# Two graph layers on one core: layer 2 with another release of its mask slots, other places for its first masks, and a last group finished tile by tile

## The chip, the cores and the metric

One core of a Trainium2 chip runs the whole program. The metric is device time in microseconds (us); the kernel before took 715.73 us, the median of 3 runs (715.26 to 716.4).

## The reference

There are N = 5000 nodes with F = 128 features. `adj` is a 5000 x 5000 matrix of zeros and ones (about 0.3% ones), `y` gives each node one of 16 classes.

```
h = relu(layernorm(x))
A = adj * (y @ y.T)                       # edges between nodes of one class
x = x + 0.9 * (A / rowsum(A)) @ h + 0.1 * h0          # layer 1
h = relu(layernorm(x))
Wh = h @ W;  f1 = Wh @ a1;  f2 = Wh @ a2
e = leaky_relu(f1 + f2.T, 0.2)                        # 5000 x 5000
att = softmax(where(adj > 0, e, -9e15))
x = x + relu(att @ Wh)                                # layer 2
```

## The kernel before, in words

The engines run programs of their own: TensorE (PE) the products, ScalarE (ACT) activations and copies, VectorE (DVE) elementwise work and reductions, GpSimd (POOL) the loads of `adj`, SyncE (SP) the other transfers. Each engine works its instructions off in program order; semaphores tie them to each other.

**Tiles.** The nodes are cut into 40 blocks of 125 (`NT`), four blocks (`T`) making one of 10 `GROUPS`. Layer 1 takes about the first 314 us: PE transposes pieces of `adj`, ACT copies them as 8-bit codes into `mask`, DVE picks out the edges of one class, and PE multiplies them with `h`. Half of `mask` is stored to memory and fetched back in layer 2, by SP.

**Layer 2, the idea.** exp(leaky_relu(f1 + f2)) is a product of a row factor and a column factor, one pair where f1 + f2 is positive and one where it is negative. So an edge goes into one of two masks, `mpos` or `mneg`, the column factors (`bwc`, `dwc`) are multiplied into the features `xm`, and the row factors (`ac`, `cc`) into the sums when ACT copies them out.

**Layer 2, the masks.** One turn q of 10 makes the output of one group of 500 nodes. It goes over 10 quads c, each of four blocks of source nodes. For a quad, `compare` writes into one of two slots of `above` whether f1 + f2 is positive: in turn 0 ACT does all four blocks, in later turns ACT does three and DVE one. Then DVE makes `mpos` (`positive`, L1101) and `mneg` (`negative`, L1109) in one of five slots (`M_SLOTS`). `compare` of quad n waits until `positive` of quad n - 2 is done (`mp_set`); `positive` of quad n waits until PE has used quad n - 5 (`m_used`).

**Layer 2, PE's turn** (L566 to L592). For each quad PE waits for both masks and runs 32 products of 258 columns: four output tiles t, four blocks j, two masks. Tile t owns two of the eight banks `ps`. After quad 9 each tile is done (`tile_done`), and ACT copies its two banks out (`evacuate`, L780), which counts `evac`; the first products of tile t in the next turn wait for that. ACT evacuates turn q - 1 in turn q behind the compares of quads 0 to 2. At the end of its turn PE itself waits for its last product, and only then counts `m_used` for quad 9:

```python
                    else:
                        pe.wait_ge(tile_done, q * T + T)
                        pe.sem_inc(m_used, 1)
```

**Between the layers.** ACT compares quads 0 and 1 while the last group goes through layer norm and projection. DVE takes the largest f2 and the largest |Wh| (`pm`), PE transposes them, DVE reduces (L1143) and scales (L1144), PE spreads the result, DVE copies it to `gm` (L1146). From `gm` follow the exponentials on ACT (L813, L814) and the column factors on DVE (L1160, L1161). Then group after group of features is scaled on DVE (`scale_features`, L1171; group 4 on ACT, L763), cast on ACT (`hi_features`, L771) and completed on DVE (`low_features`, L1179), which counts `xm_set`; PE's turn 0 waits for group c before quad c. In this loop DVE and ACT also make the masks of quads 2 to 9 of turn 0.

**The end.** After turn 9 ACT evacuates all four tiles, then runs `edgeless` (L789) and `divide` (L796), first for tiles 0 to 2 and then for tile 3 (`TAIL`); DVE's steps L1275 to L1291 go in the same two parts, and SP stores the result.

Of the kernel before, what the change touches and what calls it, by code (L numbers as in the profile page):

```python
# [33 lines left out]
ACT = mybir.ActivationFunctionType  # L34
# [9 lines left out]
P = 128  # L44
# [3 lines left out]
GROUPS = 10  # L48
GR = N // GROUPS
T = 4  # L50
RB = GR // T
CODE = P - RB
NT = GROUPS * T
GW = GR
# [30 lines left out]
QUADS = GROUPS  # L85
QUAD_W = T * GW
C_SLOTS, M_SLOTS = 2, 5
SLOT_W = QUAD_W + 4
EARLY_QUADS = 3
ACT_K = T - 1  # L90
TAIL = (range(0, T - 1), range(T - 1, T))
F1 = F + 1
# [64 lines left out]
def graph_layers(nc, x, adj, h0, y, w, a1, a2, out, spill, f1_dram):  # L157
    with ExitStack() as ctx:
# [32 lines left out]
        xm = hm[:, :, 0:4 * F1].rearrange("p k (m h c) -> p k m h c", m=2, h=2)  # L191
# [24 lines left out]
        mpos = at(12920, M_SLOTS * SLOT_W // 4, F8).rearrange("p (s c) -> p s c", s=M_SLOTS)  # L216
        mneg = at(15425, M_SLOTS * SLOT_W // 4, F8).rearrange("p (s c) -> p s c", s=M_SLOTS)
# [5 lines left out]
        bcol, dcol, bwc, dwc, sc, ac, cc = (at(20096 + NT * i, NT) for i in range(7))  # L223
# [22 lines left out]
        acc_b = ps[:, :, 0:2 * F1].rearrange("p (t m) c -> p t m c", m=2)  # L246
# [31 lines left out]
        row_set, ac_set, bw_set = sem("row_set"), sem("ac_set"), sem("bw_set")  # L278
        zx_act, zx_dve, zx_hi, xm_set = sem("zx_act"), sem("zx_dve"), sem("zx_hi"), sem("xm_set")
        reloaded, above_act = sem("reloaded"), sem("above_act")  # L280
        mp_set, mn_set, m_used = sem("mp_set"), sem("mn_set"), sem("m_used")
        tile_done, evac, fin = sem("tile_done"), sem("evac"), sem("fin")
# [166 lines left out]
        def _(pe):  # L449
# [113 lines left out]
            mean_wh()  # L563


            def turn(q, first=False):  # L566
                for c in range(QUADS):
                    if first:
                        pe.wait_ge(xm_set, c + 1)
                    pe.wait_ge(mp_set, q * QUADS + (c + 1))  # L570
                    pe.wait_ge(mn_set, q * QUADS + (c + 1))
                    for t in range(T):
                        if first and c == 0 and t == 1:
                            pe.wait_ge(mw_set, 1)
                        if first and c == 0 and t == T - 1:
                            pe.wait_ge(f1t_set, 2)
                        if c == 0 and not first:
                            pe.wait_ge(evac, q * T + (t + 1 - T))
                        for j in range(T):
                            k = T * c + j  # L580
                            for m, src in enumerate((mpos, mneg)):
                                last = nc.tensor.matmul(  # L582
                                    acc_b[:, t, m, :], src[:, c % M_SLOTS, j * GW + t * RB:j * GW + t * RB + P],
                                    xm[:, k, m].rearrange("p h c -> p (h c)"),
                                    start=(k == 0), stop=(k == NT - 1))
                        if c == QUADS - 1:
                            last.then_inc(tile_done, 1)
                    if c < QUADS - 1:
                        last.then_inc(m_used, 1)
                    else:  # L590
                        pe.wait_ge(tile_done, q * T + T)
                        pe.sem_inc(m_used, 1)  # L592

            pe.wait_ge(none_left, 2)
            for q in range(GROUPS):
                turn(q, first=q == 0)

        @block.scalar
        def _(act):
# [80 lines left out]
            def collect(p, banks):  # L680

                act.wait_ge(wh_raw, p + 1)
                nc.scalar.copy(wh[:, dsn(p * T, T), :].rearrange("p (b t) c -> p b t c", b=2),
                               banks[:, :, 0:2 * (F + 2)].rearrange("p b (t c) -> p b t c", t=2)
                               ).then_inc(wh_out, 1)
# [23 lines left out]
            for s in range(STEPS):  # L709
                octet(s)  # L710
                c = 3 + s // 2
# [17 lines left out]
            act.wait_ge(f1t_raw, 1)  # L729
            nc.scalar.copy(f1t[0][0:EARLY, :], ps[0:EARLY, 2, 0:P]).then_inc(f1t_set, 1)  # L730

            def compare(q, c, ks):

                n = q * QUADS + c
                if n >= C_SLOTS:
                    act.wait_ge(mp_set, n - C_SLOTS + 1)
                for j in ks:
                    k = c * T + j
                    last = nc.scalar.activation(above[:, c % C_SLOTS, j, :],  # L739
                                                f1b[:, q % HALF * GW:(q % HALF + 1) * GW], ACT.Relu,  # L740
                                                bias=sf2[:, k:k + 1], scale=SIGN_SCALE, saturate=False)
                last.then_inc(above_act, 1)

            deviation(GROUPS - 1)

# [5 lines left out]
            relu_h(GROUPS - 1, ps[:, 0:2, :])  # L751
            compare(0, 1, range(T))
            collect(GROUPS - 1, ps[:, 2:4, :])

            def hi_features(c):

# [57 lines left out]
            nc.scalar.activation(dcol, f2c, ACT.Exp, bias=sm[:, 1:2], scale=SLOPE).then_inc(bd_set, 1)  # L814
            act.wait_ge(f1t_raw, 2)
            nc.scalar.copy(f1t[1][0:NT - EARLY, :], ps[0:NT - EARLY, 6, 0:P]).then_inc(f1t_set, 1)
            compare(0, 2, range(T))
            act.wait_ge(f12_set, 2)
            for c in range(GROUPS):
                hi_features(c)  # L820
                if c == 0:
                    act.wait_ge(row_set, 2)
                    nc.scalar.activation(ac, ac, ACT.Exp).then_inc(ac_set, 1)
                    nc.scalar.activation(cc, cc, ACT.Exp).then_inc(ac_set, 1)
                elif c + 2 < QUADS:
                    compare(0, c + 2, range(T))
            for q in range(1, GROUPS):
                turn(q)
# [6 lines left out]
        def _(dve):  # L835
# [245 lines left out]
            def compare(q, c, ks):  # L1081

                n = q * QUADS + c
                if n >= C_SLOTS:
                    dve.wait_ge(mp_set, n - C_SLOTS + 1)
                for j in ks:
                    k = c * T + j
                    last = nc.vector.tensor_scalar(above[:, c % C_SLOTS, j, :],  # L1088
                                                   f1b[:, q % HALF * GW:(q % HALF + 1) * GW],
                                                   nf2[:, k:k + 1], 2.0, ALU.is_gt, ALU.mult, saturate=False)  # L1090
                chain(last)
# [4 lines left out]
            def positive(q, c):  # L1096
                n = q * QUADS + c
                dve.wait_ge(above_act, n + 1)
                if n >= M_SLOTS:
                    dve.wait_ge(m_used, n - M_SLOTS + 1)  # L1100
                nc.vector.scalar_tensor_tensor(  # L1101
                    mpos[:, c % M_SLOTS, 0:QUAD_W].bitcast(I32), edges(q, c), edge_bits.bitcast(I32),
                    above[:, c % C_SLOTS].rearrange("p k c -> p (k c)").bitcast(I32),
                    ALU.bitwise_and, ALU.bitwise_and).then_inc(mp_set, 1)

            def negative(q, c):
                n = q * QUADS + c
                dve.wait_ge(mp_set, n + 1)
                nc.vector.scalar_tensor_tensor(  # L1109
                    mneg[:, c % M_SLOTS, 0:QUAD_W].bitcast(I32), edges(q, c), edge_bits.bitcast(I32),  # L1110
                    mpos[:, c % M_SLOTS, 0:QUAD_W].bitcast(I32),
                    ALU.bitwise_and, ALU.bitwise_xor).then_inc(mn_set, 1)
# [26 lines left out]
            nc.vector.memset(ones2, 1.0).then_inc(ones2_set, 1)  # L1139
            dve.wait_ge(top_set, GROUPS)  # L1140
            nc.vector.tensor_reduce(pm[:, 1:2], top, AX.X, ALU.max).then_inc(pm_set, 1)
            dve.wait_ge(pm_raw, 1)
            chain(nc.vector.tensor_reduce(gt, ps[0:2, 4, 0:P], AX.X, ALU.max))  # L1143
            nc.vector.tensor_scalar(dg, ident[0:2, 0:2], gt, None, ALU.mult).then_inc(dg_set, 1)  # L1144
            dve.wait_ge(gm_raw, 1)
            chain(nc.vector.tensor_copy(gm, ps[:, 5, 0:2]))  # L1146

# [7 lines left out]
            chain(nc.vector.tensor_scalar(sc, f1c, gm[:, 0:1], None, ALU.add))  # L1155
            nc.vector.tensor_scalar(ac, sc, 1.0 - SLOPE, 0.0, ALU.mult, ALU.min).then_inc(row_set, 1)
            nc.vector.tensor_scalar(cc, sc, SLOPE - 1.0, 0.0, ALU.mult, ALU.min).then_inc(row_set, 1)
            positive(0, 2)
            dve.wait_ge(bd_set, 2)
            nc.vector.tensor_scalar(bwc, bcol, sm[:, 3:4], B_SCALE, ALU.mult, ALU.mult)  # L1160
            nc.vector.tensor_scalar(dwc, dcol, sm[:, 3:4], B_SCALE, ALU.mult, ALU.mult).then_inc(bw_set, 1)  # L1161
# [76 lines left out]
            def turn(q, back=False):  # L1238
                if back:
                    dve.wait_ge(reloaded, q * 16 - 16 * (HALF - 1))  # L1240
                dve.wait_ge(f1_in, q * 16 + 16)
                for c in range(QUADS):
                    compare(q, c, range(ACT_K, T))
                    positive(q, c)
                    if 2 * c in RESULT:
                        RESULT[2 * c](q - 1)
                    negative(q, c)
                    if 2 * c + 1 in RESULT:
                        RESULT[2 * c + 1](q - 1)
# [3 lines left out]
            chain(nc.vector.tensor_reduce(hs1, hsum, AX.X, ALU.add))  # L1253
            chain(nc.vector.tensor_scalar(hs1, hs1, 1.0 / N, None, ALU.mult))
            nc.vector.tensor_scalar(hsb, ident[:], 0.0, hs1, ALU.mult, ALU.add).then_inc(hsb_set, 1)
            negative(0, 2)
            dve.wait_ge(mean_raw, 1)
            nc.vector.tensor_scalar(mw, ps[:, 2, 0:F], sm[:, 3:4], None, ALU.mult).then_inc(mw_set, 1)
            low_features(0)
# [1 line left out]
            for c in range(1, GROUPS):  # L1261
                low_features(c)
                scale_features(c + 1)
                if c + 2 < QUADS:
                    positive(0, c + 2)
                    negative(0, c + 2)
            dve.wait_ge(xm_set, GROUPS)
            dve.sem_inc(stage_free, 1)
            for q in range(1, GROUPS):
# [46 lines left out]
```

## Time and profile before

| what | value |
|---|---|
| median of 3 runs | 715.73 us |
| the profiled execution, its own time | 715.84 us |
| its span | 713.9 us |
| mean granted PE clock | 0.978 |
| PE busy | 651.1 us (91%) |
| ACT busy | 502.2 us (70%) |
| DVE busy | 466.5 us (65%) |

A busy PE counts from the start of a product to its modelled end, so overlapping products count once. "Idle before" is the time in which the engine did nothing ahead of an instruction, with the event that ended it. Layer 2's turn 0 starts at 339.64 us of the span and turn 1 at 380.16.

### The profile page before, as it was taken

How to read it: one execution, taken by the hardware profiler on the slowest of the kernel's cores; microseconds unless marked ns; L12 is line 12 of the kernel's file. 1: busy time of each engine (PE TensorE's matmuls, PEld its weight loads, DVE VectorE, ACT ScalarE, POOL GpSimd, SP SyncE). 2: the span in 40 equal slices, each digit the busy share in tenths (PEclk: the TensorE clock that was granted, in tenths of full speed). 3: DMA queues.
4: the chain of work that ended last, by engine and by line, in shares of the span. 5: the costliest groups of instructions: out<-in, count | busy, mean ns of one | idle time of the engine just before them, and what ended most of it. 6: DMA issues, size and time to landing. Idle time of an engine off the chain costs nothing.

```text
span 713.9 us, 15831 instructions
## 1 busy us (share of the span) xinstructions
PE 651.1 (91%) x6530; PEld 573.0 (80%) x6530; DVE 466.5 (65%) x1054; ACT 502.2 (70%) x813; POOL 119.0 (17%) x182
## 2 busy tenths in 40 slices
PE   0589999999999999952999999999999999999994
PEld 0469899999998899942787888888888888888884
DVE  6667686676676765866798756565656565647452
ACT  3698787877877787755879585757576766666633
POOL 3907014435353442000000000000000000000000
PEclk9999999999999999995899999999999999999998
DMA  9999999999999999611022404040420000000000
GB/s 185 112 108 144 169 144 182 167 146 167 160 163 167 145 127 112 74 30 44 1 70 92 158 2 159 2 159 1 158 61 16 1 16 1 15 2 16 1 15 15
DMA packets 36827, 62.57 MB, mean 88 GB/s; under 512 B 9919, under 2 KB 30321, under 8 KB 35476
## 3 DMA queue, kind: packets, MB, share of 16 engines
q0 software_dynamic: 12800, 25.01, 35.0%
q1 hardware_dynamic: 22918, 36.00, 14.8%
q8 instruction: 52, 0.85, 0.5%
q10 hardware_dynamic: 1038, 0.56, 0.4%
q14 instruction: 19, 0.16, 0.1%
HBM read 121.15 MB, written 15.40 MB: 191 GB/s over the span
## 4 chain that ended last, share of the span: by engine, by line
PE 74%; DMA 9%; DVE 8%; ACT 6%; issue 2%; POOL 0%; ACTq 0%; DVEq 0%
PE ps L582 45%; PE ps L513 18%; PE ps L497 9%; DMA arena<-in_adj_dram 4%; DMA arena<-in_L_gnn_h_dram 2%; ACT arena L739 2%; ACT mask L697 1%; DMA arena<-class_code 1%; DVE arena L1179 1%; PE ps L529 1%; DVE arena L1171 1%; ACT arena L649 1%; DMA class_code<-mask 1%; DVE stage L1171 1%; DVE arena L1101 1%
## 5 line engine op out<-in xcount | busy, mean ns | idle before, releaser
L582 PE MATMUL ps<-arena 128*128 128x258 f16 x3200 | 361.3, 274 | 5.5 <-PE ps L582 2.4
L582 PEld LDWEIGHTS ps<-arena 128*128 128x128 fp8e5 x3200 | 312.0, 98 | 54.9 <-issue 7.8
L697 ACT ACTIVATE mask<-ps 128x1000 fp8e5<-128x1000 f32 x200 | 199.0, 1008 | 44.9 <-PE ps L497 43.1
L513 PE MATMUL ps<-arena 128*128 128x257 f16 x1600 | 210.2, 274 | 1.8 <-DVE arena L1039 1.5
L739 ACT ACTIVATE arena<-arena 128x500 fp8e5<-128x500 f32 x310 | 192.4, 700 | 14.4 <-DVE arena L1101 14.4
L1039 DVE TENSOR_SCALAR arena<-mask 128x1000 fp8e5<-128x1000 uint8 x200 | 138.8, 695 | 79.4 <-ACT mask L697 76.5
L513 PEld LDWEIGHTS ps<-arena 128*128 128x128 fp8e5 x1600 | 147.7, 97 | 20.6 <-DVE arena L1039 2.4
L1101 DVE SCALAR_TENSOR_TENSOR arena<-mask,const,arena 128x500 int32<-128x500 int32 x100 | 73.9, 739 | 121.8 <-ACT arena L739 68.9
L497 PE MATMUL ps<-arena 128*128 128x125 fp8e5 x1400 | 107.1, 220 | 11.6 <-DMA arena<-class_code 6.8
L423 POOL DMA_DIRECT2D arena<-in_adj_dram x140 | 93.7, 676 | 118.0 <-PE ps L497 107.1
L497 PEld LDWEIGHTS ps<-arena 128*128 128x128 fp8e5 x1400 | 92.2, 99 | 18.5 <-DMA arena<-class_code 6.9
L780 ACT ACTIVATE stage<-ps,arena 128x258 f32<-128x258 f32 x40 | 19.0, 475 | 87.9 <-PE ps L582 87.0
L1109 DVE SCALAR_TENSOR_TENSOR arena<-mask,const,arena 128x500 int32<-128x500 int32 x100 | 73.8, 738 | 2.2
L1088 DVE TENSOR_SCALAR arena<-arena 128x500 fp8e5<-128x500 f32 x90 | 42.5, 472 | 0.2 <-DVE arena L1179 0.2
L796 ACT ACTIVATE stage<-stage,rec 128x128 f32<-128x128 f32 x40 | 12.9, 391 | 11.3 <-DVE stage L1219 10.1
L780 ACT ACTIVATE arena<-ps,arena 128x258 f32<-128x258 f32 x40 | 18.7, 468 | 0.0
L430 POOL TENSOR_TENSOR arena<-arena 128x512 f32<-128x512 f32 x5 | 6.4, 1273 | 56.9 <-ACT arena L668 56.9
L672 ACT ACTIVATE inv<-mv,const 128x4 f32<-128x4 f32 x10 | 3.0, 298 | 17.5 <-DVE mv L986 17.5
L924 DVE TENSOR_SCALAR arena<-xs,mv,inv 128x128 f32<-128x128 f32 x52 | 15.2, 340 | 0.0
L497 PE MATMUL ps<-arena,mask 128*128 128x125 fp8e5 x200 | 15.1, 218 | 0.0
L522 PE MATMUL ps<-ident,arena 128*128 128x128 f32 x40 | 6.6, 290 | 8.7 <-DVE arena L924 8.7
L497 PEld LDWEIGHTS ps<-arena,mask 128*128 128x128 fp8e5 x200 | 13.0, 98 | 0.9 <-ACT mask L697 0.2
(143 smaller groups left out, 287.9 us busy)
## 6 DMA issues: line engine op xcount, KB each, us to landing
mask_spill<-mask SPq DMA_DIRECT2D x20, 625.0 KB, 10.3
mask<-mask_spill SPq DMA_DIRECT2D x5, 2500.0 KB, 9.8
arena<-in_adj_dram POOLq DMA_DIRECT2D x35, 327.7 KB, 23.8
arena<-in_adj_dram POOLq DMA_DIRECT2D x35, 219.2 KB, 21.8
arena<-f_row SPq DMA_DIRECT2D x10, 250.0 KB, 6.3
xs<-in_x_dram SPq DMA_DIRECT2D x9, 256.0 KB, 5.9
arena<-in_L_gnn_h_dram SPq DMA_DIRECT2D x9, 256.0 KB
out_dram<-xs SPq DMA_DIRECT2D x10, 224.0 KB
```

The costliest lines, as they stand in the source:

```text
L423: pool.dma_start(block_of(u)[lo:hi, c0:c1], adj[u * RB + lo:u * RB + hi, c0:c1]).then_inc(landed(u)[0][piece], 16)
L497: last = nc.tensor.matmul(banks[:, i // 4, i % 4 * RB:(i % 4 + 1) * RB], block_of(u)[:, c:c + P], pick[:, g % 2, t * RB:(t + 1) * RB], sta ...
L513: last = nc.tensor.matmul(acc_a(u), gbuf[:, s % 4, i, :], hm[:, k, 0:F + F1], start=(k == 0), stop=(k == NT - 1))
L582: last = nc.tensor.matmul(acc_b[:, t, m, :], src[:, c % M_SLOTS, j * GW + t * RB:j * GW + t * RB + P], xm[:, k, m].rearrange("p h c -> p ( ...
L697: nc.scalar.activation(mask[:, g % HALF, o * KS:(o + 1) * KS, t * RB:(t + 1) * RB].rearrange("p (b k) c -> p b k c", b=2), banks_of(("octe ...
L739: last = nc.scalar.activation(above[:, c % C_SLOTS, j, :], f1b[:, q % HALF * GW:(q % HALF + 1) * GW], ACT.Relu, bias=sf2[:, k:k + 1], scal ...
L780: last = nc.scalar.activation(raw[m][:, t].rearrange("p h c -> p (h c)"), acc_b[:, t, m, :], ACT.Copy, scale=factor[:, dsn(g4 + t, 1)])
L924: last = nc.vector.tensor_scalar(dst[:, t, :], one(xs, k), mv[:, dsn(k, 1), 0], inv[:, dsn(k, 1)], ALU.subtract, ALU.mult)
L1039: nc.vector.tensor_scalar(gbuf[:, s % 4, :, 0:RB], mask[:, g % HALF, o * KS:(o + 1) * KS, t * RB:(t + 1) * RB].bitcast(U8), float(SAME_COD ...
L1088: last = nc.vector.tensor_scalar(above[:, c % C_SLOTS, j, :], f1b[:, q % HALF * GW:(q % HALF + 1) * GW], nf2[:, k:k + 1], 2.0, ALU.is_gt, ...
L1101: nc.vector.scalar_tensor_tensor(mpos[:, c % M_SLOTS, 0:QUAD_W].bitcast(I32), edges(q, c), edge_bits.bitcast(I32), above[:, c % C_SLOTS].r ...
L1109: nc.vector.scalar_tensor_tensor(mneg[:, c % M_SLOTS, 0:QUAD_W].bitcast(I32), edges(q, c), edge_bits.bitcast(I32), mpos[:, c % M_SLOTS, 0: ...
```

## The change

Four edits.

- PE no longer waits for its own last product at the end of a turn. `m_used` counts only quads 0 to 8 of a turn; for a slot last used by quad 9, DVE's `positive` waits for `tile_done` of that turn.
- On ACT, the compares of quad 2 and of two blocks of quad 3 of turn 0 move ahead of the exponentials that need `gm`; quad 3's other two blocks stand where all four of quad 3 stood. The exponentials of the row factors (L823, L824) move ahead of the first cast.
- On DVE, `positive(0, 2)` moves ahead of L1143 and `negative(0, 2)` behind L1144. In the loop over the groups the masks of quad c + 1 instead of c + 2 follow the scaling of group c + 1, so quads 3 to 9 come one pass later.
- In turn 9, PE takes quads 0 to 5 as before; then it waits for the masks of quads 6 to 9 and goes tile by tile, 32 products each, through these four quads.

```diff
-EARLY_QUADS = 3
+LAST_QUADS = 4
...
+            def scatter(t, c):
+                for j in range(T):
+                    k = T * c + j
+                    for m, src in enumerate((mpos, mneg)):
+                        last = nc.tensor.matmul(...)
+                if c == QUADS - 1:
+                    last.then_inc(tile_done, 1)
+                return last
+
+            def turn(q):
+                together = QUADS if q < GROUPS - 1 else QUADS - LAST_QUADS
                 for c in range(QUADS):
...
                     pe.wait_ge(mp_set, q * QUADS + (c + 1))
                     pe.wait_ge(mn_set, q * QUADS + (c + 1))
+                    if c >= together:
+                        continue
                     for t in range(T):
...
-                        if c == 0 and not first:
+                        if c == 0 and q:
                             pe.wait_ge(evac, q * T + (t + 1 - T))
...
+                        last = scatter(t, c)
                     if c < QUADS - 1:
                         last.then_inc(m_used, 1)
-                    else:
-                        pe.wait_ge(tile_done, q * T + T)
-                        pe.sem_inc(m_used, 1)
+                for t in range(T):
+                    for c in range(together, QUADS):
+                        scatter(t, c)
...
             compare(0, 1, range(T))
             collect(GROUPS - 1, ps[:, 2:4, :])
+            compare(0, 2, range(T))
+            compare(0, 3, range(2), last_ks=False)
...
-            compare(0, 2, range(T))
+            act.wait_ge(row_set, 2)
+            nc.scalar.activation(ac, ac, ACT.Exp).then_inc(ac_set, 1)
+            nc.scalar.activation(cc, cc, ACT.Exp).then_inc(ac_set, 1)
             act.wait_ge(f12_set, 2)
             for c in range(GROUPS):
                 hi_features(c)
-                if c == 0:
-                    act.wait_ge(row_set, 2)
-                    nc.scalar.activation(ac, ac, ACT.Exp).then_inc(ac_set, 1)
-                    nc.scalar.activation(cc, cc, ACT.Exp).then_inc(ac_set, 1)
-                elif c + 2 < QUADS:
+                if c == 1:
+                    compare(0, 3, range(2, T))
+                if 2 <= c < QUADS - 2:
                     compare(0, c + 2, range(T))
...
                 if n >= M_SLOTS:
-                    dve.wait_ge(m_used, n - M_SLOTS + 1)
+                    before, b = (n - M_SLOTS) // QUADS, (n - M_SLOTS) % QUADS
+                    if b == QUADS - 1:
+                        dve.wait_ge(tile_done, (before + 1) * T)
+                    else:
+                        dve.wait_ge(m_used, before * (QUADS - 1) + b + 1)
...
             nc.vector.tensor_reduce(pm[:, 1:2], top, AX.X, ALU.max).then_inc(pm_set, 1)
+            positive(0, 2)
             dve.wait_ge(pm_raw, 1)
             chain(nc.vector.tensor_reduce(gt, ps[0:2, 4, 0:P], AX.X, ALU.max))
             nc.vector.tensor_scalar(dg, ident[0:2, 0:2], gt, None, ALU.mult).then_inc(dg_set, 1)
+            negative(0, 2)
             dve.wait_ge(gm_raw, 1)
...
-            positive(0, 2)
             dve.wait_ge(bd_set, 2)
...
-            negative(0, 2)
             dve.wait_ge(mean_raw, 1)
...
             for c in range(1, GROUPS):
                 low_features(c)
                 scale_features(c + 1)
-                if c + 2 < QUADS:
-                    positive(0, c + 2)
-                    negative(0, c + 2)
+                if 3 <= c + 1 < QUADS:
+                    positive(0, c + 1)
+                    negative(0, c + 1)
```

## Rows read from the trace of the kernel before

**Rows 1.** The page, chain that ended last: shares of the span by engine.

```profile
PE 74%; DMA 9%; DVE 8%; ACT 6%; issue 2%; POOL 0%; ACTq 0%; DVEq 0%
```

**Rows 2.** The chain in order of time: start us, us, what.

```profile
380.16 35.82 PE ps L582 x320
416.27 35.82 PE ps L582 x320
...
669.02 34.92 PE ps L582 x312
```

**Rows 3.** The page, costliest groups: busy, mean ns of one, idle before, releaser.

```profile
L582 PE MATMUL ps<-arena 128*128 128x258 f16 x3200 | 361.3, 274 | 5.5 <-PE ps L582 2.4
```

**Rows 4.** Waits of PE from 380 us on: us in total, times, longest us.

```profile
PE ps L582 <- PE ps L582: 2.4, 8, 0.3
```

**Rows 5.** Timeline of ACT around the end of turn 2: start us, us, instruction, idle before.

```profile
449.90 0.47 ACT L780 ACTIVATE arena<-ps,arena 128x258 f32<-128x258 f32 x1
...
451.22 0.48 ACT L780 ACTIVATE stage<-ps,arena 128x258 f32<-128x258 f32 x1
...
452.11 0.47 ACT L780 ACTIVATE stage<-ps,arena 128x258 f32<-128x258 f32 x1
```

**Rows 6.** Timeline of all engines between the layers, 325 to 347 us.

```profile
325.89 0.57 ACT L683 COPY arena<-ps 128x520 f32<-128x520 f32 x1
...
329.34 0.28 DVE L1143 TENSOR_REDUCE arena<-ps 2x1 f32<-2x128 f32 x1 [0.55 <-PE ps L554]
...
330.61 0.16 DVE L1146 COPY arena<-ps 128x2 f32<-128x2 f32 x1 [0.74 <-PE ps L557]
...
331.65 2.51 ACT L739 ACTIVATE arena<-arena 128x500 fp8e5<-128x500 f32 x4
...
334.20 0.74 DVE L1101 SCALAR_TENSOR_TENSOR arena<-mask,const,arena 128x500 int32<-128x500 int32 x1 [2.19 <-ACT arena L739]
334.85 0.24 DVE L1160 TENSOR_SCALAR arena<-arena 128x40 f32<-128x40 f32 x1
...
339.64 12.63 PE L582 MATMUL ps<-arena 128*128 128x258 f16 x89 [1.63 <-issue]
...
344.36 1.06 ACT L771 CAST arena<-stage 128x1032 f16<-128x1032 f32 x1
...
345.73 1.23 DVE L1179 TENSOR_TENSOR arena<-stage,arena 128x1032 f16<-128x1032 f32 x1
```

**Rows 7.** Timeline of all engines in turn 0, from 352 us to turn 1.

```profile
355.15 1.23 DVE L1179 TENSOR_TENSOR arena<-stage,arena 128x1032 f16<-128x1032 f32 x1 [1.93 <-ACT arena L771]
...
371.48 1.30 DVE L1171 TENSOR_TENSOR arena<-arena 128x516 f32<-128x516 f32 x2
...
372.81 1.06 ACT L771 CAST arena<-arena 128x1032 f16<-128x1032 f32 x1 [2.72 <-DVE arena L1171]
373.77 5.52 ACT L739 ACTIVATE arena<-arena 128x500 fp8e5<-128x500 f32 x9
373.90 1.23 DVE L1179 TENSOR_TENSOR arena<-arena 128x1032 f16<-128x1032 f32 x1 [1.13 <-ACT arena L771]
...
379.20 0.46 ACT L780 ACTIVATE stage<-ps,arena 128x258 f32<-128x258 f32 x1
...
380.16 20.10 PE L582 MATMUL ps<-arena 128*128 128x258 f16 x179 [1.23 <-ACT arena L780]
```

**Rows 8.** Busy time by window: PE, PEld, DVE, ACT, POOL, granted clock, DMA.

```profile
344.80:345.00 0.20, 0.20 (x3) 0.13 (x2) 0.20 (x1) 0.20 (x1) 0.00 (x0) 0.57 0.00 0
```

**Rows 9.** Timeline of all engines in turn 9: the last mask.

```profile
688.39 0.73 DVE L1109 SCALAR_TENSOR_TENSOR arena<-mask,const,arena 128x500 int32<-128x500 int32 x1
```

**Rows 10.** Timeline of all engines at the end, from 704.84 us.

```profile
704.84 0.97 DVE L1275 TENSOR_TENSOR stage<-stage,arena 128x774 f32<-128x774 f32 x1 [15.71 <-ACT arena L780]
...
706.64 0.98 ACT L789 ACTIVATE arena<-arena,den 128x128 f32<-128x128 f32 x3 [0.94 <-DVE den L1277]
...
707.73 0.56 DVE L1284 TENSOR_TENSOR stage<-stage,arena 128x384 f32<-128x384 f32 x1 [0.45 <-ACT arena L789]
```

More of the change, by code:

```diff
@@ L563, in _ @@
             mean_wh()
-            def turn(q, first=False):
+            def scatter(t, c):
+                for j in range(T):
+                    k = T * c + j
+                    for m, src in enumerate((mpos, mneg)):
+                        last = nc.tensor.matmul(
+                            acc_b[:, t, m, :], src[:, c % M_SLOTS, j * GW + t * RB:j * GW + t * RB + P],
+                            xm[:, k, m].rearrange("p h c -> p (h c)"),
+                            start=(k == 0), stop=(k == NT - 1))
+                if c == QUADS - 1:
[3 more added lines that the diff above has]
+                together = QUADS if q < GROUPS - 1 else QUADS - LAST_QUADS
                 for c in range(QUADS):
-                    if first:
+                    if q == 0:
                         pe.wait_ge(xm_set, c + 1)
@@ L571, in turn @@
                     pe.wait_ge(mn_set, q * QUADS + (c + 1))
+                    if c >= together:
+                        continue
                     for t in range(T):
-                        if first and c == 0 and t == 1:
+                        if q == 0 and c == 0 and t == 1:
                             pe.wait_ge(mw_set, 1)
-                        if first and c == 0 and t == T - 1:
+                        if q == 0 and c == 0 and t == T - 1:
                             pe.wait_ge(f1t_set, 2)
-                        if c == 0 and not first:
+                        if c == 0 and q:
                             pe.wait_ge(evac, q * T + (t + 1 - T))
[L579 to L587, printed above, removed]
+                        last = scatter(t, c)
                     if c < QUADS - 1:
                         last.then_inc(m_used, 1)
-                    else:
-                        pe.wait_ge(tile_done, q * T + T)
-                        pe.sem_inc(m_used, 1)
+                for t in range(T):
+                    for c in range(together, QUADS):
+                        scatter(t, c)
             pe.wait_ge(none_left, 2)
             for q in range(GROUPS):
-                turn(q, first=q == 0)
+                turn(q)
         @block.scalar
@@ L730, in _, with compare @@
             nc.scalar.copy(f1t[0][0:EARLY, :], ps[0:EARLY, 2, 0:P]).then_inc(f1t_set, 1)
-            def compare(q, c, ks):
+            def compare(q, c, ks, last_ks=True):
                 n = q * QUADS + c
@@ L741, in compare @@
                                                 bias=sf2[:, k:k + 1], scale=SIGN_SCALE, saturate=False)
-                last.then_inc(above_act, 1)
+                if last_ks:
+                    last.then_inc(above_act, 1)
             deviation(GROUPS - 1)
```

## The prediction

> **What bounds the kernel now.** I read the chain of waits first. Its shares by engine say that PE carries 74% of the span [rows 1]; in order of time, its last part is PE alone, one piece of 320 products per turn from 380.16 us to the end of turn 9 [rows 2]. So in turns 1 to 9 a microsecond counts if PE loses it, and work of ACT or DVE counts only where PE waits for it. The waits of PE from 380 us on show what PE loses there: eight waits of 0.3 us for its own earlier products [rows 4]. No row has PE waiting for a mask in these turns. Then I read the timeline of all engines between the layers, because there PE has little to do and the chain runs through ACT and DVE: the reader is to look for the longest idle time in brackets on the engine that the others wait for [rows 6], and to follow it through turn 0 to the start of turn 1 [rows 7]. Last comes the timeline behind the last product, where the order of ACT's instructions decides [rows 10].
>
> **Turn ends.** The eight turns 1 to 8 start 36.11 us apart: (669.02 - 380.16) / 8 [rows 2]. What would they take without the pause? ACT's copies of tiles 2 and 3 at the end of turn 2 start 0.89 us apart, as the tiles become ready [rows 5]; a tile is 8 products, so the pace is 0.111 us a product, and 320 of them take 35.65 us. The pause costs 36.11 - 35.65 = 0.46 us. That is more than the 0.3 us of the idle rows [rows 4], because the last product of a turn lasts 274 ns [rows 3], while in the stream the next one would have begun after 111 ns: the wait lays bare 0.16 us of overlap as well. Take the wait away, and what is late next? The first products of the next turn's tile t wait for the copy of tile t. Tile 0's second copy ends at 450.37 (449.90 + 0.47), 1.7 us before the last product ends at about 452.09; tile 3's copies start at 452.11 and need some 0.9 us, and PE wants that bank 2.7 us (three tiles of 0.89) into the turn [rows 5]. So nothing takes the wait's place. On DVE the new wait stands before `positive` of quad 4; behind it queue that quad's `negative`, results and later masks, as before, and it ends when the same last tile ends. I take 8 x 0.46 = 3.7 us. The lower end is zero, if the stream needs a break there anyway; the idle rows give 8 x 0.3 = 2.4.
>
> The Trainium skill, "Perfetto Trace Analysis", section "Tensor Engine Instruction (MATMUL, LD_WEIGHTS)", says that the end of a product in a profile is estimated from its size. By that the 0.3 us of idle time hangs on a modelled end; starts are recorded. The start-to-start reckoning above rests on starts alone and gives 3.7 us; the idle rows would give 2.4.
>
> **Between the layers.** DVE waits 2.19 us for ACT's four compares of quad 2, which ACT could begin only at 331.65, behind the exponentials; then `positive(0, 2)` holds up the column factors by another 0.65 us, from 334.20 to L1160 at 334.85 [rows 6]. All features of turn 0 come after that. After the change ACT makes these compares behind its copy at 325.89: that ends at 326.46, four compares take 2.5 us as in the row at 331.65, so they end at about 328.9, and quad 3's first two at about 330.1, before ACT has to run the exponentials (behind L1146 of 330.61). ACT waited there, so on ACT this is free. On DVE `positive` runs from 328.9 to 329.6, and L1143, which began at 329.34, begins about 0.3 us later. `negative`, 0.74 us, lies in the 0.74 us in which DVE waited for PE before L1146 [rows 6]. If that cover were short, its price is the part that sticks out, at most 0.74. So the column factors come 2.19 + 0.65 - 0.3 = 2.5 us earlier, and with them group 0's features and PE's start of turn 0, 339.64 before, 337.1 after. The row factors' exponentials, some 0.5 us, now precede the first cast, in time in which ACT waits for the first scaling.
>
> In turn 0 the loop keeps its work: per group a subtraction, a scaling, two masks. Only the first passes have fewer masks. Group 2's subtraction began at 345.73, behind quad 3's masks, though its cast had ended at 345.42 (344.36 + 1.06) [rows 6]; with those masks a pass later it gains 0.3 more, 2.8 in all. The one place where ACT is the late one, group 4, shifts along, since the masks that ACT's later compares wait for are done in time [rows 7]. The last scaling (371.48) and cast (372.81) come 2.8 us earlier.
>
> Then the start of turn 1. PE was not its bound: it idled 1.23 us and waited for ACT's copy of tile 0, which began at 379.20, because ACT first had to make nine compares of turn 1, 5.52 us, behind the last cast [rows 7]. All this follows the last cast, so turn 1 starts 2.8 us earlier, at 377.4. Is PE done by then? The last group's features come 2.8 us earlier too, behind the last masks (373.90 + 1.23 - 2.8 = 372.3 against 375.1) [rows 7], and one quad is 32 x 0.111 = 3.6 us: 375.9. The term is 2.8 us. Its bounds: 2.0, if the two masks on DVE stretch the maximum's chain by all that they last, 0.74 + 0.65, instead of 0.3; and 3.2, if they cost nothing.
>
> **The last turn.** Tile by tile PE has the same 320 products. It starts tile by tile after quad 5, 6 x 3.57 = 21.4 us into the turn, at 690.4 on the old clock; the last mask, which it now waits for there, was done at 689.12 (688.39 + 0.73) [rows 9]. The margin is 1.3 us; without it PE would wait by what is missing. Tiles 0 to 2 now end 10.7, 7.1 and 3.6 us before the last product. DVE's sums for them, which began at 704.84, the end of the last product, hide behind PE. But the end does not come earlier by all of that: ACT copies all four tiles before its first `edgeless`, so the last tile's copies stand before it. `edgeless` began at 706.64 after 0.94 us of idle time, spent waiting for DVE [rows 10]. This idle time is what goes; DVE's L1284 at 707.73 waits for `edgeless`, and the rest follows in order. The term is 0.94 us, between 0 and that.
>
> **The sum.** 3.7 + 2.8 + 0.9 = 7.4 us. The profiled execution took 715.84 us, 1.9 of them around its span of 713.9, and stands 0.1 above the median of 715.73: 715.84 - 7.4 = 708.4. Its own range is 707.4 to 709.3.
>
> **Rivals.**
> - *Only the idle rows come back* at the turn ends: 2.4 for 3.7, so 709.7. For it speaks the view of waits [rows 4], against it the starts [rows 2, 5].
> - *A new pause at the turn ends*, by the copies of the tiles or by the new wait on DVE: no gain there, 708.4 + 3.7 = 712.1; then the edit doesn't do what it says. Against it: tile 0 is copied 1.7 us ahead [rows 5].
> - *The gain between the layers is lost in turn 0*, to the masks that now come later, or to PE, of whose 375.9 only 1.5 us are free before 377.4: 708.4 + 2.8 = 711.2 at most. For it speaks how tight DVE's passes are; against it that nothing is added to a pass.
> - *Slower: PE's clock rises later in turn 0.* In the row at 344.80 the granted clock goes from 0.5 to 1.0 of full speed, 1.2 to 2.4 GHz [rows 8], 5.3 us after PE started turn 0 at 339.64, out of idle time [rows 6]. At the lower level a product takes twice as long (about 0.215 us for 0.111), so each us of a later rise costs PE 0.48 us. If it rises 5.3 us after the start again, or at 344.9 again, PE has the time; it becomes the bound from 9 us after its start on, and eats the whole 7.4 us at some 15 us later, 24 us after its start. Beyond 27 it makes the kernel slower by over 0.2%, at 717.2 and up. Against it speaks that PE has a backlog of products from its start on, as before. The Trainium skill, "TensorE: Matmul & The Clock Gate", section "What's actually happening", says that the moment of the rise isn't tied to the first product; no row here shows two starts to compare.
>
> **How the numbers follow.** Chances: the forecast 0.66, only the idle rows 0.12, a new pause 0.07, the gain between the layers lost 0.10, the clock 0.03, and 0.02 for no change at all by causes that cancel. The predicted time is the likeliest, 708.4. The range 707.0 to 711.4 holds the forecast, the first rival and the third, with bounds of the second term, and leaves out about 0.15. Differences under 0.2%, 1.4 us, can hardly be told from none. Every case but the last two is faster by more: 0.95 faster, 0.02 the same, 0.03 slower.
>
> **What would show it.** Starts of turns 1 to 9 are 35.65 us apart, and no wait of PE for itself is left. DVE's 2.19 us of idle time before 334.20 is gone, and L1160 comes at about 332.3; turn 0 starts near 337.1 and turn 1 near 377.4, still behind ACT's copy. In turn 9 PE has no pause before its last four tiles. The first `edgeless` of the end starts some 0.9 us behind the last product instead of 1.8. The prediction is wrong if turn starts stay 36.1 us apart, if turn 1 starts at 380, or if turn 9 gets longer.

## The result, and the profile after

The changed kernel takes 707.8 us (median of 4 runs, 707.56 to 707.93), 0.9892 of the time before (95% interval 0.9879 to 0.9904). The forecast was 708.4 us with a range of 707.0 to 711.4. In the profiled executions the span went from 713.9 to 705.9 us, by 8.0, and the traces split this into four terms:

| where | before | after | term | forecast |
|---|---|---|---|---|
| start of ACT's first compares of layer 2 | 320.41 | 320.25 | 0.16 | none |
| from there to the start of turn 1 | 59.75 | 56.74 | 3.01 | 2.8 |
| turns 1 to 9, first product's start to last product's end | 324.68 | 320.99 | 3.69 | 3.7 |
| from the last product's end to the end of the span | 9.06 | 7.92 | 1.14 | 0.94 |

The first term is layer 1, which the edits don't touch and which ends some tenths earlier or later in every trace; so places are compared below from ACT's first compares on.

The chain of the changed kernel in order of time (start us, us, what) answers to [rows 2]. Where the kernel before had nine pieces with a break between each two, there is one piece of 2880 products. Without the last one's 274 ns that is (320.99 - 0.27) / 2879 = 0.1114 us from start to start, or 35.65 us a turn.

```profile
376.99 320.99 PE ps L571 x2880
```

PE's waits in layer 2 from 372 us on (us in total, times, longest us) answer to [rows 4]: the eight waits for itself are gone, and one wait for ACT's copy at the start of turn 1 is left.

```profile
PE ps L571 <- ACT arena L791: 1.0, 1, 1.0
```

Between the layers (timeline, all engines; answers to [rows 6]) `positive` at 328.76 and `negative` at 329.86 lie around L1159 and L1160, the reduction and the scaling that were L1143 and L1144. The wait of 2.19 us is gone: L1176, which was L1160, follows the row factors at once.

```profile
320.25 2.50 ACT L747 ACTIVATE arena<-arena 128x500 fp8e5<-128x500 f32 x4
...
328.76 0.74 DVE L1116 SCALAR_TENSOR_TENSOR arena<-mask,const,arena 128x500 int32<-128x500 int32 x1
...
329.41 0.27 DVE L1159 TENSOR_REDUCE arena<-ps 2x1 f32<-2x128 f32 x1
...
329.86 0.72 DVE L1124 SCALAR_TENSOR_TENSOR arena<-mask,const,arena 128x500 int32<-128x500 int32 x1
...
330.67 0.16 DVE L1163 COPY arena<-ps 128x2 f32<-128x2 f32 x1
...
331.99 0.24 DVE L1176 TENSOR_SCALAR arena<-arena 128x40 f32<-128x40 f32 x1
...
336.78 13.47 PE L571 MATMUL ps<-arena 128*128 128x258 f16 x100 [1.63 <-issue]
...
342.60 1.23 DVE L1195 TENSOR_TENSOR arena<-stage,arena 128x1032 f16<-128x1032 f32 x1 [1.13 <-ACT arena L782]
```

The kernel before has its first compares at 320.41:

```profile
320.41 2.50 ACT L739 ACTIVATE arena<-arena 128x500 fp8e5<-128x500 f32 x4
```

The end of turn 0 (timeline, answers to [rows 7]): cast, nine compares, copy, and PE behind the copy, in the same order.

```profile
369.63 1.06 ACT L782 CAST arena<-arena 128x1032 f16<-128x1032 f32 x1 [2.72 <-DVE arena L1187]
...
370.60 5.52 ACT L747 ACTIVATE arena<-arena 128x500 fp8e5<-128x500 f32 x9
...
376.03 0.46 ACT L791 ACTIVATE stage<-ps,arena 128x258 f32<-128x258 f32 x1
...
376.99 5.17 PE L571 MATMUL ps<-arena 128*128 128x258 f16 x45 [1.03 <-ACT arena L791]
```

The end (timeline, answers to [rows 9, 10]; the last product ends at 376.99 + 320.99 = 697.98). The last mask is done at 682.27, and PE's one piece shows no pause before the last four tiles. DVE's sums for tiles 0 to 2 now start at 695.32, and `edgeless` (L800) starts right behind tile 3's second copy.

```profile
681.54 0.73 DVE L1124 SCALAR_TENSOR_TENSOR arena<-mask,const,arena 128x500 int32<-128x500 int32 x1
...
695.32 0.97 DVE L1290 TENSOR_TENSOR stage<-stage,arena 128x774 f32<-128x774 f32 x1 [13.04 <-ACT arena L791]
...
698.38 0.47 ACT L791 ACTIVATE arena<-ps,arena 128x258 f32<-128x258 f32 x1
698.74 0.97 ACT L800 ACTIVATE arena<-arena,den 128x128 f32<-128x128 f32 x3
699.81 0.56 DVE L1299 TENSOR_TENSOR stage<-stage,arena 128x384 f32<-128x384 f32 x1 [2.06 <-ACT arena L800]
700.29 0.42 DVE L1290 TENSOR_TENSOR stage<-stage,arena 128x258 f32<-128x258 f32 x1
```

### The profile page after: what moved, and what is told of

It reads as the page before. It is cut to its first block, busy times and chain, and to the rows that moved or that the text cites. A ratio compares the mean times of both kernels' runs of the same rounds, so it can differ in the third digit from the quotient of the medians.

```text
span 705.9 us, 15821 instructions
## 1 busy us (share of the span) xinstructions
PE 650.2 (92%) x6530; PEld 573.1 (81%) x6530; DVE 466.4 (66%) x1054; ACT 502.7 (71%) x813; POOL 119.7 (17%) x182
## 4 chain that ended last, share of the span: by engine, by line
PE 75%; DMA 11%; DVE 6%; ACT 5%; issue 1%; POOL 1%; ACTq 0%; DVEq 0%
PE ps L571 47%; PE ps L513 18%; PE ps L497 9%; DMA arena<-in_adj_dram 9%; ACT arena L747 1%; ACT mask L705 1%; DMA arena<-class_code 1%; DVE arena L1195 1%; ACT arena L657 1%; PE ps L529 1%; DMA class_code<-mask 1%; DVE arena L1187 1%; DMA mask<-in_L_gnn_y_dram 1%; ACT arena L782 1%; PE ps L522 1%
```

## The experiments

Times are medians; the ratio with its 95% interval is to the kernel before, run beside it on the same chip. The kernel before took 715.26 to 715.54 us beside the experiments and 715.7 beside the changed kernel, so times of kernels that did not run side by side compare to some 0.4 us; where less counts, the traces decide. Line numbers shift by a few lines from kernel to kernel.

### The turn ends: which part of them cost?

**The wait alone, put back.**

```diff
                 for t in range(T):
                     for c in range(together, QUADS):
                         scatter(t, c)
+                pe.wait_ge(tile_done, q * T + T)
```

> The changed kernel, with PE's wait for its own last product put back at the end of every turn; all else stays. Overlap theory: the wait costs 0.46 us at each of the eight turn ends from 1 to 8, because the last product's 274 ns lie bare and no longer overlap with the next one; 707.8 + 3.7 = 711.5, and turns start 36.11 us apart. Idle-row rival: only the 0.3 us of idle time that the view of waits shows, 707.8 + 2.4 = 710.2. Rival that the turn ends hardly matter and the gain came from elsewhere: 707.8.

709.71 us, 0.992 (0.9907 to 0.9934): 1.9 us slower than the changed kernel, half of what was expected and below the rival too. In the chain (start us, us, what; first two and last of nine pieces) the turns start (663.50 - 376.47) / 8 = 35.88 us apart, 0.23 above 35.65.

```profile
376.47 35.82 PE ps L571 x320
412.34 35.83 PE ps L571 x320
...
663.50 35.83 PE ps L571 x320
```

The reader is to see one more thing: a piece ends at 376.47 + 35.82 = 412.29 and the next starts at 412.34, so nearly no idle time shows, and PE's waits list no wait for itself here, though 0.23 us are lost. Most of the loss is overlap: 0.16 us by the profile's 274 ns and the 111 ns from start to start, against 0.05 of idle time. So the overlap theory is right for its 0.16 us, but most of the 0.3 us of idle time in [rows 4] is not the wait's.

**The wait, 8 products earlier.**

```diff
+                pe.wait_ge(tile_done, q * T + T - 1)
```

> The changed kernel, where PE waits at the end of a turn for the last product of tile 2 instead of tile 3, so 8 products earlier, while tile 3's products still run. Overlap theory: the price comes from the drained pipeline alone, so it is gone: 707.8, turns 35.64 us apart. Rival: any wait of PE at this place costs by itself, by holding back the next turn's weight loads: up to 707.8 + 3.7 = 711.5.

707.85 us, 0.9892 (0.9878 to 0.9905), and one unbroken piece:

```profile
377.03 320.99 PE ps L571 x2880
```

A wait that is met while eight products are still to run costs nothing. What costs is waiting for the last one.

**The wait behind every quad.**

```diff
                     if c < QUADS - 1:
                         last.then_inc(m_used, 1)
+                        pe.wait_ge(m_used, q * (QUADS - 1) + c + 1)
```

> The changed kernel, where PE waits for its own last product behind each quad that counts m_used: 9 places in turns 0 to 8, 6 in turn 9. In turns 1 to 9 these are 78 places. Overlap theory: 78 x 0.46 = 35.9, and up to 9 x 0.46 = 4.1 more in turn 0, where some of it lies in PE's waits for features: 743.7 to 747.8, a turn takes 35.64 + 9 x 0.46 = 39.8 us. Idle-row rival: 78 x 0.3 = 23.4 and up to 2.7 more: 731.2 to 733.9, a turn takes 38.3 us. No reason to expect the granted clock to fall with pauses this short; if it did the time would be far above both.

725.81 us, 1.0142 (1.0128 to 1.0155): 18.0 us for 78 places, 0.23 each, as in the first experiment. Quads start 3.80 us apart instead of 32 x 0.1114 = 3.565. The nine places in turn 0 cost nothing: turn 1 starts 376.16 - 319.43 = 56.73 us behind ACT's first compares, as in the changed kernel (56.74; timeline, then chain).

```profile
319.43 2.50 ACT L748 ACTIVATE arena<-arena 128x500 fp8e5<-128x500 f32 x4
```

```profile
376.16 3.74 PE ps L571 x32
...
651.72 3.75 PE ps L571 x32
655.52 3.75 PE ps L571 x32
```

So the wait's price is settled at 0.23 us. But that of the kernel before was 0.46, and both theories had taken its whole price for the wait's. What else stood there is the second instruction, the increment.

**Wait and increment.** The spare semaphore is read by nobody.

```diff
+        spare = sem("spare")
...
+                pe.wait_ge(tile_done, q * T + T)
+                pe.sem_inc(spare, 1)
```

> The changed kernel, with both instructions put back at the end of every turn: PE's wait for its own last product, and behind it an increment by PE of a semaphore (a spare one that nobody reads). The wait alone was found to cost 0.24 us a turn end (turns start 35.88 us apart), half of the 0.46 of the kernel before. Theory that the increment behind the wait is the other half: turns start 36.11 us apart, 707.8 + 8 x 0.46 = 711.5. Rival, the release of DVE's slot in the kernel before made the difference (m_used there, tile_done here), and the increment is free: 35.88 us, 709.7.

711.53 us, 0.9942 (0.9929 to 0.9954), 3.7 us slower than the changed kernel. Turns start (665.83 - 376.94) / 8 = 36.11 us apart, and the idle time is back: 376.94 + 35.82 = 412.76, next start 413.08.

```profile
376.94 35.82 PE ps L572 x320
413.08 35.82 PE ps L572 x320
...
665.83 35.81 PE ps L572 x320
```

**The increment alone.**

```diff
+        spare = sem("spare")
...
+                pe.sem_inc(spare, 1)
```

> The changed kernel with the increment alone: at the end of every turn PE increments the spare semaphore, without a wait ahead. Theory that an increment costs PE's queue its 0.23 us wherever it stands: turns start 35.87 us apart, 709.7. Rival, it costs only where PE has run dry, behind the wait, and is hidden while products are still queued: 35.64 us, 707.8.

707.61 us, 0.9889 (0.9874 to 0.9905), one unbroken piece again:

```profile
376.89 320.99 PE ps L572 x2880
```

So 0.46 us = 0.23 for the wait for the last product + 0.23 for the increment behind it, and the increment is free without that wait, where PE still has products queued. Not run: another instruction in the increment's place, or the increment behind a wait that is met early.

**This edit in the kernel before.** Only PE's two instructions go, and DVE waits for `tile_done` in place of quad 9's `m_used`; nothing else of the change (PE's half of the edit is shown; DVE's is that of the change).

```diff
                     if c < QUADS - 1:
                         last.then_inc(m_used, 1)
-                    else:
-                        pe.wait_ge(tile_done, q * T + T)
-                        pe.sem_inc(m_used, 1)
```

> The kernel before with one edit alone: PE doesn't wait for its own last product, and DVE waits for tile_done where a slot was last used by quad 9. If the edits add up, 715.7 - 3.7 = 712.0, turns 35.64 us apart, turn 1 starts at 380.2 as before. Idle-row rival: 713.3. If the edits help each other, more than 712.0.

711.83 us, 0.9945 (0.9933 to 0.9958): 3.6 us less than the kernel before beside it (715.43). Turn 1 starts 379.39 - 319.64 = 59.75 us behind ACT's first compares, as in the kernel before, and no break is left (timeline, then chain, which leaves PE 8 products before the end):

```profile
319.64 2.50 ACT L736 ACTIVATE arena<-arena 128x500 fp8e5<-128x500 f32 x4
```

```profile
379.39 320.10 PE ps L582 x2872
```

The edits add up: put back one at a time, PE's two instructions cost 3.7 us (above), the places between the layers 3.0 and the old last turn 1.2 (both below), 7.9 in all, which is the whole gain.

### Between the layers

**All places as before.** ACT's and DVE's work between the layers as in the kernel before, the rest changed (core of the edit):

```diff
-            compare(0, 2, range(T))
-            compare(0, 3, range(2), last_ks=False)
...
-            positive(0, 2)
             dve.wait_ge(pm_raw, 1)
...
+            positive(0, 2)
             dve.wait_ge(bd_set, 2)
...
-                if 3 <= c + 1 < QUADS:
-                    positive(0, c + 1)
-                    negative(0, c + 1)
+                if c + 2 < QUADS:
+                    positive(0, c + 2)
+                    negative(0, c + 2)
```

> The changed kernel with all that lies between the layers in the places of the kernel before (ACT's compares and row factors, DVE's masks of quad 2 and the loop's masks), without PE's wait and with the last turn tile by tile. If the edits add up: turn 1 starts at 380.2 instead of 377.0, 707.8 + 3.0 = 710.8. Rival: part of the 3.2 us by which turn 1 started earlier came from layer 1 and not from this edit (the last chain of layer 1 stood 0.16 us earlier): 710.6 or less.

710.83 us, 0.9937 (0.9925 to 0.995). The idle time is back on DVE (timeline and chain):

```profile
320.20 2.50 ACT L747 ACTIVATE arena<-arena 128x500 fp8e5<-128x500 f32 x4
...
333.99 0.74 DVE L1114 SCALAR_TENSOR_TENSOR arena<-mask,const,arena 128x500 int32<-128x500 int32 x1 [2.18 <-ACT arena L747]
```

```profile
379.96 320.99 PE ps L571 x2880
```

From the first compares to turn 1 it is 379.96 - 320.20 = 59.76 us, as in the kernel before (59.75). The edit is worth 3.0 us. The early compares, the early masks and the row factors' exponentials were put back only together.

**Only the loop as before**, the early compares and masks as changed (the last six lines of that diff alone).

> The changed kernel, where the loop over the groups makes the masks of quad c + 2 again, as before, while the early compares and masks stay. Theory (the 0.3 us that group 2's subtraction gains by the later masks is carried on to turn 1 by ACT's chain through group 4): turn 1 starts some 0.3 us later, at 377.3. Rival, that ACT's and DVE's idle time before group 4 swallows it: 377.0 as in the changed kernel. Second rival, that the later masks cost PE something in turn 0: earlier than 377.0.

708.62 us in a single run, with layer 1 half a us longer (first compares at 320.78), so the time says little and the trace is read.

```profile
320.78 2.50 ACT L747 ACTIVATE arena<-arena 128x500 fp8e5<-128x500 f32 x4
...
342.04 1.06 ACT L782 CAST arena<-stage 128x1032 f16<-128x1032 f32 x1 [1.30 <-DVE stage L1187]
342.69 0.74 DVE L1124 SCALAR_TENSOR_TENSOR arena<-mask,const,arena 128x500 int32<-128x500 int32 x1
...
343.34 1.23 DVE L1195 TENSOR_TENSOR arena<-stage,arena 128x1032 f16<-128x1032 f32 x1
```

```profile
377.78 320.99 PE ps L571 x2880
```

Turn 1 starts 57.00 us behind the first compares, against 56.74: 0.26 us later, near the 0.3 of the theory. Group 2's subtraction (343.34) again stands behind quad 3's masks, though its cast ended at 343.10; it starts 22.56 us behind the first compares, against 22.35 in the changed kernel, and group 4 and the last cast come as much or a little more later (last cast 49.65 against 49.38).

### The end

**Turn 9 in the old order.**

```diff
-LAST_QUADS = 4
+LAST_QUADS = 0
```

> The changed kernel with turn 9 in the order of the other turns (all four tiles of a quad, quad after quad), all else as changed. By the two traces the time from the last product to the end of the span went from 9.06 to 7.92 us: 707.8 + 1.1 = 708.9, the first edgeless 1.8 us behind the last product's end again. Rival: tile by tile also costs PE something in turn 9 (a pause before the last four tiles), then less than 1.1.

708.99 us, 0.9907 (0.9893 to 0.992), 1.2 above the changed kernel. The last product ends at 377.37 + 320.10 + 0.89 (for the last 8 of 2880 products, at which the chain leaves PE) = 698.36, and `edgeless` starts 1.81 us behind, waiting for DVE again. From the first product of turn 1 to there it is 320.99 us, so PE's turn 9 is as long in either order; from there to the end of the span it is 9.04 us, against 7.92.

```profile
377.37 320.10 PE ps L571 x2872
```

```profile
700.17 0.99 ACT L800 ACTIVATE arena<-arena,den 128x128 f32<-128x128 f32 x3 [0.94 <-DVE den L1292]
```

**ACT's order at the end.** If tile 3's copies are what holds back `edgeless`, they should go behind it (core of the edit):

```diff
-            evacuate(GROUPS - 1)
-            for i, tiles in enumerate(TAIL):
-                edgeless(GROUPS - 1, i, tiles)
-                divide(GROUPS - 1, i, tiles)
+            evacuate(GROUPS - 1, TAIL[0])
+            edgeless(GROUPS - 1, 0, TAIL[0])
+            evacuate(GROUPS - 1, TAIL[1])
+            divide(GROUPS - 1, 0, TAIL[0])
+            edgeless(GROUPS - 1, 1, TAIL[1])
+            divide(GROUPS - 1, 1, TAIL[1])
```

> The changed kernel with another order on ACT at the end: copies of tiles 0 to 2, their edgeless, then the copies of tile 3, then divide for tiles 0 to 2 and tile 3's own steps. In the changed kernel edgeless of tiles 0 to 2 starts only at 698.74, behind tile 3's copies, though DVE had made its input at 697.09; DVE's first step for tile 3 then waits in order until 700.29. Theory that this order is what kept back the rest of the gain of the last turn: edgeless runs from 697.1 to 698.1, beside PE's last products, tile 3's copies end at 698.9 and its first DVE step starts at 698.95: 707.8 - 1.3 = 706.5. Rival: the store of the result sets the end, 707.8.

706.41 us, 0.9876 (0.986 to 0.9893), 1.4 less. In the timeline `edgeless` starts ahead of the last product's end (376.79 + 320.99 = 697.78, its turns being as long as in the changed kernel), and DVE takes up tile 3 at 698.74, 0.96 us behind it, against 2.31 in the changed kernel. From the last product to the end of the span it is 704.4 - 697.78 = 6.62 us, 1.30 less.

```profile
696.92 0.98 ACT L800 ACTIVATE arena<-arena,den 128x128 f32<-128x128 f32 x3 [1.83 <-DVE den L1294]
...
698.74 0.43 DVE L1292 TENSOR_TENSOR stage<-stage,arena 128x258 f32<-128x258 f32 x1 [0.17 <-ACT arena L791]
```

### The start of turn 1, and both together

**Earlier copies of turn 0.**

```diff
-                    if c == 2:
+                    if c == (1 if q == 1 else 2):
                         act.wait_ge(ac_set, 2)
                         evacuate(q - 1)
```

> The changed kernel with ACT's copies of turn 0 behind two instead of three compares of turn 1. In the changed kernel PE stands still for 1.03 us before turn 1 until ACT has copied tile 0, while tile 0 was ready 2.9 us before. With 1.85 us of compares less ahead of them the copies begin at about 374.2, and turn 1 follows turn 0 without a break, also without the 0.16 us of bare overlap: 707.8 - 1.2 = 706.6. Rival: ACT now waits for tile 3 before its third compare, and the masks of quad 2 of turn 1 come too late: 707.8 or more.

706.57 us, 0.9874 (0.986 to 0.9889), 1.2 less. ACT copies from 374.19 on, and in the chain turns 0 and 1 have grown together: the piece begins with quad 9 of turn 0 and holds 2880 + 32 products. Ahead of it PE still takes 3.78 us a quad in turn 0 (372.20 - 368.42) instead of 3.565, since it waits for each group's features from DVE; so that loop bounds the start of turn 1 now.

```profile
368.42 3.74 PE ps L571 x32
372.20 324.57 PE ps L571 x2912
```

**Both.** The diffs of the last two kernels together.

> Both edits together, the order at the end and the early copies. They lie in different places, so they add up: 707.8 - 1.3 - 1.2 = 705.3. If one of them moves what the other waits for, more than that.

704.87 us, 0.9853 (0.9838 to 0.9867), the fastest kernel here and 2.9 below the changed one. The two gains together make 2.6; layer 1 was also some 0.7 us shorter in this trace (first compares at 319.53), which no edit explains.

```profile
319.53 2.50 ACT L747 ACTIVATE arena<-arena 128x500 fp8e5<-128x500 f32 x4
```

## Why the prediction was right

**Turn ends: the size was right, its cause half wrong.** 3.69 us came for 3.7, and the experiment with this edit alone gives 3.6. The prediction's step "That is more than the 0.3 us of the idle rows [...], because the last product of a turn lasts 274 ns [...]: the wait lays bare 0.16 us of overlap as well" put all of the 0.46 us down to the wait, 0.30 as idle time and 0.16 as overlap. The overlap is the wait's, as said; but with the wait alone only 0.05 us of idle time shows and 0.23 us are lost, and the other 0.23 come from PE's increment behind it. That the size came out is luck as far as the cause goes: it was taken from starts, which hold whatever stands at the turn's end, and both instructions went together. Had the increment been kept out and the wait left in, the same reasoning would have been off by half. The new wait on DVE and the copies of the tiles cost nothing, as forecast.

The Trainium skill, "Perfetto Trace Analysis", section "Tensor Engine Instruction (MATMUL, LD_WEIGHTS)", calls the end of a product an estimate. No run here tests that; what the traces show is that idle time, which hangs on these ends, understates the price: 0.05 for 0.23 us a turn with the wait alone.

**Between the layers: right, 0.2 too small.** L1143 was to begin 0.3 us later by the masks on DVE; it began 0.23 later and `gm` 0.22 (330.67 - 320.25 = 10.42 against 330.61 - 320.41 = 10.20), so `negative` hid behind PE as forecast. The column factors came 2.70 us earlier for the 2.5 forecast (11.74 against 14.44). Group 2 added 0.27 for 0.3 (the run with the old loop gives 0.21 at group 2 and 0.26 at turn 1), and the rest of turn 0 carried 3.0 us through to ACT's copy and PE's start, as forecast. PE's last quad of turn 0 ended at 336.78 + 39.18 = 375.96, as forecast (375.9), so ACT's copy still came last. Nothing was lost to the later masks. The term's lower bound was reckoned wrongly: with all of 0.74 + 0.65 instead of 0.3 it is 2.8 + 0.3 - 1.39 = 1.7 us, not 2.0.

**The last turn: the mechanism right, the size 0.2 too small and above its own bound** (between 0 and 0.94). No pause before the last four tiles: the last mask was there in time (682.27, 1.3 us ahead: turn 9 starts at 376.99 + 8 x 35.65 = 662.2 and its six quads of 3.565 us end at 683.6). ACT's order kept the gain down as said: `edgeless` starts 0.76 us behind the last product for 1.80 before, 1.04 and not 0.94 of gain, since `edgeless`, now right behind a copy, starts 0.1 us before that copy has ended (698.74 against 698.38 + 0.47). The remaining 0.1 us lies behind `edgeless`, nearly all of it behind DVE's last step, where the result is stored. The run with another order shows what this order held back: 1.3 to 1.4 us.

**The sum.** The time came out 0.6 us below the forecast of 708.4: 0.2 each by the last two terms, and 0.16 by layer 1, which no edit touches; the rest is rounding and the spread of runs. The upper ends of the three terms (3.7, 3.2 and 0.94) give 708.0, so the 707.4 at which the prediction's "own range" begins is not worked out from them.

**The clock** rose in time. In the changed kernel the granted clock of the 0.2 us from 341.2 was 0.71, between its two levels of 0.5 and 1.0 (1.2 and 2.4 GHz), and 1.0 after (windows: PE, PEld, DVE, ACT, POOL, granted clock, DMA):

```profile
341.20:341.40 0.20, 0.20 (x4) 0.14 (x2) 0.20 (x1) 0.00 (x0) 0.00 (x0) 0.71 0.00 0
341.40:341.60 0.20, 0.20 (x4) 0.19 (x2) 0.07 (x1) 0.10 (x1) 0.00 (x0) 1.00 0.00 0
```

That is 4.5 us after PE's start at 336.78; in the kernel before it was 5.3 us [rows 6, 8], well before the 9 us from which, by the prediction's estimate, it would have cost anything. The Trainium skill, "TensorE: Matmul & The Clock Gate", section "What's actually happening", says that the moment isn't tied to the first product. The traces agree: read in the same way from windows of 0.2 us in all fourteen, the rise comes 3.2 us (the old loop) to 5.8 us (both, and the increment alone) behind PE's start of turn 0, and kernels with the same work up to there differ by over 2 us (3.5 with the wait alone put back, 5.8 with the increment alone). The rival was not provoked by a run: a rise later than 5.9 us was not seen.

## What to carry to other kernels

Take the price of a pause in a stream of products from the starts of what lies on both sides of it, not from the idle time between them: here the idle rows held 0.3 of 0.46 us, and with the wait alone 0.05 of 0.23. An engine that should go on should not wait for its own last instruction to tell another engine that a buffer is free; let the other engine wait for the event itself, as DVE does here. And when work of one engine is made earlier, look at the first instruction behind it on the next engine in order: here the order on ACT held back 1.3 us at the end and 1.2 us at the start of turn 1.

## What the runs showed of the hardware that had not been expected

An increment by PE costs nothing while products are queued (35.65 us a turn with it and without), and 0.23 us behind a wait that holds PE until its last product is done (36.11 against 35.88). Why an instruction that does so little costs that much there is not settled: the runs show that it costs behind the held wait and not without it, not what PE does in the meantime, nor whether another instruction there would cost the same. A wait that is met while eight products are still to run costs nothing.
